# First phase's attention: values as weights, division on GpSimd, scores five units ahead

**Profile.** One profiled execution on the slowest core, in us unless ns is written; L12 is line 12 of the kernel. 1 busy time (PEld: TensorE's weight loads), 2 busy tenths in 40 slices (PEclk: granted clock), 3 DMA queues, 4 the chain that ended last, 5 costly groups with the idle time before them and its releaser, 6 DMA issues.

```text
span 4029.2 us, 89895 instructions
## 1 busy us (share of the span) xinstructions
PE 3603.0 (89%) x31382; PEld 2357.0 (58%) x31382; DVE 2841.8 (71%) x6218; ACT 2005.0 (50%) x4602; POOL 1474.9 (37%) x1379
## 2 busy tenths in 40 slices
PE   5999999999999999947889889889898898898986
PEld 3555555555555555524666666666666666666665
DVE  3666666666666665648887887887878878878761
ACT  2444444444444444424565665655555646555552
POOL 2111111111111111124665565564645555646441
PEclk9999999999999999978999999999999999999986
DMA  2000000000000000021111111111111111111110
GB/s 113 1 16 0 16 0 16 0 16 0 0 16 0 16 0 16 0 80 25 34 35 21 50 27 34 37 34 42 35 21 50 27 34 43 29 42 35 21 42 6
DMA packets 298996, 104.09 MB, mean 26 GB/s; under 512 B 273264, under 2 KB 286832, under 8 KB 297840
## 3 DMA queue, kind: packets, MB, share of 16 engines
q1 hardware_dynamic: 298624, 99.33, 10.1%
HBM read 73.87 MB, written 25.95 MB: 25 GB/s over the span
## 4 chain that ended last, share of the span: by engine, by line
PE 25%; DVE 14%; ACT 8%; issue 7%; POOL 2%; DMA 0%; DVEq 0%; SPq 0%; ACTq 0%; POOLq 0%
DVE d_acc L1569 5%; PE d_ps L1971 3%; PE d_ps L2089 3%; PE d_ps L2108 3%; PE d_ps L1933 3%; PE d_ps L2074 2%; PE d_ps L1897 2%; DVE d_m L1580 1%; ACT d_on L1393 1%; DVE d_AT L1618 1%; PE d_ps L1950 1%; POOL d_qk L1185 1%; PE d_ps L1942 1%; PE d_ps L2084 1%; ACT d_acc L1315 1%
## 5 line engine op out<-in xcount | busy, mean ns | idle before, releaser
L242 POOL TENSOR_TENSOR f_qk<-f_m 128x512 f32<-128x512 f32 x128 | 162.9, 1272 | 1288.8 <-DVE f_m L431 1288.8
L1569 DVE SCALAR_TENSOR_TENSOR d_acc<-d_ps,d_cw,d_acc 128x511 f32<-128x511 f32 (+2 forms) x594 | 438.5, 743 | 64.4 <-ACT d_acc L1315 50.4
L1897 PE MATMUL d_ps<-d_xnT,d_wqkv 128*128 128x512 f32 x792 | 405.9, 638 | 12.4 <-DVE d_acc L1569 10.2
L330 ACT ACTIVATE f_pr<-f_sm,f_nb,f_qsc 128x256 f32<-128x256 f32 (+1 forms) x512 | 289.1, 566 | 160.9 <-DVE f_nb L468 159.0
L731 PE MATMUL f_ps<-f_m,f_w 128*128 128x512 f32 (+1 forms) x704 | 308.6, 594 | 14.5 <-DVE f_m L512 14.5
L1350 ACT ACTIVATE d_m<-d_qk 128x512 f32<-128x512 f32 x130 | 81.6, 628 | 402.8 <-POOL d_qk L1185 402.8
L462 DVE CUSTOM_DVE_ANT_0 f_sm<-f_ps,f_mask 128x256 f32<-128x256 f32 (+1 forms) x512 | 179.8, 387 | 134.6 <-PE f_ps L638 128.8
L1190 POOL TENSOR_TENSOR d_rn<-d_ss,d_mhalf 128x8 f32<-128x8 f32 x129 | 222.6, 1726 | 139.2 <-DVE d_ss L1590 138.4
L663 PE MATMUL f_ps<-f_v,f_pT 128*128 128x64 f32 x1792 | 237.1, 273 | 19.3 <-DVE f_pT L476 19.3
L731 PEld LDWEIGHTS f_ps<-f_m,f_w 128*128 128x128 f32 (+1 forms) x704 | 131.3, 188 | 188.8 <-issue 185.0
L663 PEld LDWEIGHTS f_ps<-f_v,f_pT 128*128 128x128 f32 x1792 | 219.8, 191 | 37.1 <-DVE f_pT L476 26.4
(11 more groups left out here) (216 smaller groups left out, 8871.4 us busy)
## 6 DMA issues: line engine op xcount, KB each, us to landing
d_wqkv<-in_dwqkv SPq DMA_DIRECT2D x33, 768.0 KB, 4.3
blocks_scratch<-d_LT SPq DMA_DIRECT2D x128, 64.0 KB, 2.0
d_T<-inverse_scratch SPq DMA_DIRECT2D x128, 64.0 KB, 2.3
f_xin<-in_x SPq DMA_DIRECT2D x9, 512.0 KB, 4.3
d_xnT<-xnT_scratch SPq DMA_DIRECT2D x9, 512.0 KB, 4.9
xnT_scratch<-f_xT SPq DMA_DIRECT2D x8, 512.0 KB, 3.4
gate_scratch<-f_gate SPq DMA_DIRECT2D x8, 512.0 KB, 2.7
d_xnG<-xnT_scratch SPq DMA_DIRECT2D x8, 512.0 KB, 3.6
```

Source lines behind the costliest of these rows:

```text
L330: nc.scalar.activation(pr[:, u % AHEAD, j, k0:], sm[:, u % AHEAD, j, k0:], ACT.Exp, bias=nb[:, u % AHEAD, j:j + 1], scale=qsc[:, 0, w, h:h ...
L1569: V.scalar_tensor_tensor(out=a[:, k:], in0=ps[:, CV_BANK[n], 0:T - k], scalar=cw[:, X, s * CT + t, TAPS - 1 - k:TAPS - k], in1=a[:, k:], o ...
L1897: last = mm(ps[:, CV_BANK[n], :], wqkv[:, X, k, t * P:(t + 1) * P], xnT[:, k, :], start=k == 0, stop=k == KC - 1)
```

**Timings so far.**

- time, median of 3 runs: 4029.97 us (4029.56 to 4031.91)
- the profiled execution: its own time, its span: 4031.0 us, 4029.2 us
- mean granted TensorE clock: 0.965
- busy: TensorE, VectorE, ScalarE, GpSimd: 89%, 71%, 50%, 37% of the span
- one attention stretch, 925.7 to 957.8 us: 32.1 us: TensorE busy 30.9, VectorE 23.7, ScalarE 19.7, GpSimd 0.0; granted clock 1.00
- the projection behind it, 957.8 to 965.4 us: 7.6 us: TensorE busy 7.6

**Task.**

```python
def local_attention(q, k, v):            # HEADS = 8, DIM_HEAD = 64, WINDOW = 128
    ...
    sim = jnp.einsum('bhwid,bhwjd->bhwij', bq, bk)      # each window looks at itself and the one before
    mask = (i < j) | (i > j + WINDOW) | (j == -1)
    sim = jnp.where(mask, -jnp.finfo(sim.dtype).max, sim)
    attn = jax.nn.softmax(sim, axis=-1)
    out = jnp.einsum('bhwij,bhwjd->bhwid', attn, bv)
    return out.reshape(b, h, n, d)

def _layer(x, ...):
    h = shift_token(x)
    q, k, v = jnp.split(h @ wqkv, 3, axis=-1)
    q = l2norm(q) * qs
    k = l2norm(k) * ksc
    q, k = rotary_xpos(q, k)
    o = local_attention(q, k, v)
    x = x + o @ wo
    ...                                  # layer norm, gated feed-forward with exact gelu
    return x

x_in = x
xn = _layernorm(x)
s = delta_rule_branch(xn)                # second phase
g = silu(_L0_ffn_ref(xn, ...))           # first phase: DEPTH = 2 layers
out = x_in + s * g
```

**Modification.** In `weigh_v` the values become the weights (128 rows, 64 columns) and the transposed probabilities move (128 columns); the two heads of a pair land in partitions 0 to 63 and 64 to 127 of PSUM, already transposed, in bank 6 or 7 by the window's parity. `transpose_o`, `osb` and `window_out` go; ScalarE copies `oT` straight from those banks, one window later than before. The division by the row sums is made on the probabilities: VectorE takes the reciprocal of two row sums per unit (`row_sums`), and GpSimd multiplies the unit's probabilities in place before they are transposed. Scores and maxima are made 5 units ahead instead of 3, with 5 buffers for probabilities and 3 for masked scores. The row maxima are accumulated into a PSUM column, and scores now wait for the scaled maxima (`nb_rdy`) instead of the masked scores.

```diff
--- before.py
+++ after.py
@@ -29,7 +29,10 @@
 TURN = ((1, 0), (1, 1), (0, 0), (0, 1), (1, 2), (0, 2), (0, 3), (1, 3))
 DVE_TURN = (3, 5, 7)
 WARM = 2
-AHEAD = 3
+AHEAD = 5
+NSM = 3
+LATE = 1
+NPR = 5
 UP_BANK = (4, 6, 0)
 
 
@@ -89,14 +92,12 @@
     qsc = sb("qsc", [P, 2, NT, FH])
     qT = sb("qT", [P, PAIRS, T])
     kT = sb("kT", [P, PAIRS, T])
-    sm = sb("sm", [P, AHEAD, 2, 2 * P])
-    pr = sb("pr", [P, AHEAD, 2, 2 * P])
-    mx = sb("mx", [P, AHEAD, 2])
-    nb = sb("nb", [P, AHEAD, 2])
+    sm = sb("sm", [P, NSM, 2, 2 * P])
+    pr = sb("pr", [P, NPR, 2, 2 * P])
+    nb = sb("nb", [P, NSM, 2])
     rsum = sb("rsum", [P, NT, FH])
     rinv = sb("rinv", [P, NT, FH])
     pT = sb("pT", [P, 2, 4, P])
-    osb = sb("osb", [P, 2, INNER])
     oT = sb("oT", [P, PAIRS, T])
     xc, xsq = m1, m2
     std = sb("std", [P, T])
@@ -141,8 +142,7 @@
     pT_rdy = sem("pT_rdy")
     o_ps = sem("o_ps")
     ri_rdy = sem("ri_rdy")
-    o_rdy = sem("o_rdy")
-    oT_ps = sem("oT_ps")
+    pn_rdy = sem("pn_rdy")
     oT_rdy = sem("oT_rdy")
     wo_ps = sem("wo_ps")
     x1_rdy = sem("x1_rdy")
@@ -248,11 +248,19 @@
                 pool.sem_inc(passed, 1)
                 nc.gpsimd.memset(hh[:, FULL, :], 0.0).then_inc(zw_rdy, 1)
 
+                for u in range(NT * PAIRS):
+                    w, h = u // PAIRS, 2 * (u % PAIRS)
+                    k0 = P if w == 0 else 0
+                    pool.wait_ge(ri_rdy, 1 + it * NT * PAIRS + u + 1)
+                    pu = pr[:, u % NPR, :, k0:]
+                    nc.gpsimd.tensor_tensor(pu, pu, rinv[:, w, h:h + 2].rearrange("p (j o) -> p j o", o=1)
+                                            .to_broadcast([P, 2, 2 * P - k0]), ALU.mult).then_inc(pn_rdy, 1)
+
     def evac_oT(act, it, w):
-        act.wait_ge(oT_ps, 1 + it * NT + w + 1)
+        act.wait_ge(o_ps, 1 + it * NT * PAIRS + PAIRS * (w + 1))
         if w == 0:
             act.wait_ge(wo_ps, 1 + it * KC)
-        nc.scalar.activation(oT[:, :, w * P:(w + 1) * P], ps[:, 7, :].rearrange("p (a t) -> p a t", a=PAIRS),
+        nc.scalar.activation(oT[:, :, w * P:(w + 1) * P], ps[:, 6 + w % 2, :].rearrange("p (a t) -> p a t", a=PAIRS),
                              ACT.Copy).then_inc(oT_rdy, 1)
 
     @block.scalar
@@ -321,17 +329,18 @@
                 for u in range(NT * PAIRS):
                     w = u // PAIRS
                     act.wait_ge(nb_rdy, 1 + it * NT * PAIRS + u + 1)
-                    act.wait_ge(pT_ps, 1 + it * NT * PAIRS + max(0, u - AHEAD + 1))
+                    act.wait_ge(pT_ps, 1 + it * NT * PAIRS + max(0, u - NPR + 1))
                     k0 = P if w == 0 else 0
                     for j in range(2):
                         h = 2 * (u % PAIRS) + j
                         if u == 0 and j == 0:
-                            act.wait_ge(o_rdy, 1 + it * NT)
-                        nc.scalar.activation(pr[:, u % AHEAD, j, k0:], sm[:, u % AHEAD, j, k0:], ACT.Exp,
-                                             bias=nb[:, u % AHEAD, j:j + 1], scale=qsc[:, 0, w, h:h + 1],
+                            act.wait_ge(ri_rdy, 1 + it * NT * PAIRS)
+                        nc.scalar.activation(pr[:, u % NPR, j, k0:], sm[:, u % NSM, j, k0:], ACT.Exp,
+                                             bias=nb[:, u % NSM, j:j + 1], scale=qsc[:, 0, w, h:h + 1],
                                              accum_out=rsum[:, w, h:h + 1]).then_inc(pr_rdy, 1)
-                    if u % PAIRS == PAIRS - 1 and w > 0:
-                        evac_oT(act, it, w - 1)
+                    if u % PAIRS == LATE and w > 1:
+                        evac_oT(act, it, w - 2)
+                evac_oT(act, it, NT - 2)
                 evac_oT(act, it, NT - 1)
                 table(it, 2, ACT.Sqrt)
 
@@ -456,16 +465,18 @@
                     w = u // PAIRS
                     k0 = P if w == 0 else 0
                     dve.wait_ge(sc_ps, 1 + it * NT * PAIRS + u + 1)
-                    dve.wait_ge(pr_rdy, 1 + it * NT * FH + max(0, 2 * (u - AHEAD + 1)))
+                    dve.wait_ge(pr_rdy, 1 + it * NT * FH + max(0, 2 * (u - NSM + 1)))
                     dve.sem_inc(passed, 1)
                     for j in range(2):
                         nc.vector.tensor_tensor_reduce(
-                            out=sm[:, u % AHEAD, j, k0:], in0=ps[:, 2 * (u % 2) + j, k0:2 * P],
+                            out=sm[:, u % NSM, j, k0:], in0=ps[:, 2 * (u % 2) + j, k0:2 * P],
                             in1=mask[:, k0:], scale=1.0, scalar=-3e38, op0=ALU.add, op1=ALU.max,
-                            accum_out=mx[:, u % AHEAD, j:j + 1]).then_inc(sm_rdy, 1)
+                            accum_out=ps[:, 2 * (u % 2) + j, 2 * P:2 * P + 1]).then_inc(sm_rdy, 1)
                     dve.wait_ge(sm_rdy, 1 + it * NT * FH + 2 * u + 2)
                     h = 2 * (u % PAIRS)
-                    nc.vector.tensor_tensor(nb[:, u % AHEAD, :], mx[:, u % AHEAD, :], qsc[:, 1, w, h:h + 2],
+                    nc.vector.tensor_tensor(nb[:, u % NSM, :].rearrange("p (j o) -> p j o", o=1),
+                                            ps[:, 2 * (u % 2):2 * (u % 2) + 2, 2 * P:2 * P + 1],
+                                            qsc[:, 1, w, h:h + 2].rearrange("p (j o) -> p j o", o=1),
                                             ALU.mult).then_inc(nb_rdy, 1)
 
                 def evac_pT(u):
@@ -477,26 +488,22 @@
                                           ps[:, 4 + u % 2, :].rearrange("p (j k t) -> p j k t", j=2, k=2)[:, :, k0:, :]
                                           ).then_inc(pT_rdy, 1)
 
-                def window_out(w):
-                    dve.wait_ge(pr_rdy, 1 + it * NT * FH + FH * (w + 1))
-                    nc.vector.reciprocal(rinv[:, w, :], rsum[:, w, :]).then_inc(ri_rdy, 1)
-                    dve.wait_ge(ri_rdy, 1 + it * NT + w + 1)
-                    dve.wait_ge(o_ps, 1 + it * NT * PAIRS + PAIRS * (w + 1))
-                    dve.wait_ge(oT_ps, 1 + it * NT + max(0, w - 1))
-                    nc.vector.tensor_tensor(osb[:, w % 2, :].rearrange("p (h d) -> p h d", h=FH),
-                                            ps[:, 6, :].rearrange("p (h d) -> p h d", h=FH),
-                                            rinv[:, w, :].rearrange("p (h o) -> p h o", o=1)
-                                            .to_broadcast([P, FH, DH]), ALU.mult).then_inc(o_rdy, 1)
+                def row_sums(u):
+                    w, h = u // PAIRS, 2 * (u % PAIRS)
+                    dve.wait_ge(pr_rdy, 1 + it * NT * FH + 2 * u + 2)
+                    nc.vector.reciprocal(rinv[:, w, h:h + 2], rsum[:, w, h:h + 2]).then_inc(ri_rdy, 1)
 
                 U = NT * PAIRS
                 for u in range(AHEAD):
                     masked_max(u)
+                    if u >= 2:
+                        row_sums(u - 2)
                 for u in range(U):
+                    if u + 3 < U:
+                        row_sums(u + 3)
                     evac_pT(u)
                     if u + AHEAD < U:
                         masked_max(u + AHEAD)
-                    if u % PAIRS == PAIRS - 1:
-                        window_out(u // PAIRS)
 
                 if l == 0:
                     dve.wait_ge(xT_rdy, 1 + b * KC + KC)
@@ -631,7 +638,7 @@
                         pe.wait_ge(qkT_rdy, 1 + (it + 1) * (2 * NT - len(DVE_TURN)))
                         pe.wait_ge(qkT_dve, 1 + (it + 1) * len(DVE_TURN))
                     else:
-                        pe.wait_ge(sm_rdy, 1 + it * NT * FH + 2 * (u - 1))
+                        pe.wait_ge(nb_rdy, 1 + it * NT * PAIRS + u - 1)
                     k0 = P if w == 0 else 0
                     for j in range(2):
                         rows = slice(j * DH, (j + 1) * DH)
@@ -641,12 +648,12 @@
 
                 def transpose_p(u):
                     w = u // PAIRS
-                    pe.wait_ge(pr_rdy, 1 + it * NT * FH + 2 * u + 2)
+                    pe.wait_ge(pn_rdy, 1 + it * NT * PAIRS + u + 1)
                     pe.wait_ge(pT_rdy, 1 + it * NT * PAIRS + max(0, u - 1))
                     for j in range(2):
                         for k in range(1 if w == 0 else 0, 2):
                             last = nc.tensor.transpose(ps[:, 4 + u % 2, (2 * j + k) * P:(2 * j + k + 1) * P],
-                                                       pr[:, u % AHEAD, j, k * P:(k + 1) * P], ident[:, :])
+                                                       pr[:, u % NPR, j, k * P:(k + 1) * P], ident[:, :])
                     last.then_inc(pT_ps, 1)
 
                 def weigh_v(u):
@@ -654,24 +661,15 @@
                     pe.wait_ge(pT_rdy, 1 + it * NT * PAIRS + u + 1)
                     if u == 0:
                         pe.wait_ge(v_rdy, 1 + it * NT + NT)
-                    if a == 0:
-                        pe.wait_ge(o_rdy, 1 + it * NT + w)
+                    if a == 0 and w >= 2:
+                        pe.wait_ge(oT_rdy, 1 + it * NT + w - 1)
                     k0 = 1 if w == 0 else 0
```

(27 more changed lines are left out.)

**Outcome.** Change in run time: -1.8%.

The changed kernel takes 3952.86 us, median of 4 runs (3952.33 to 3960.21), beside 4030.94 us for the kernel before (the three runs of the table before and one more, 4029.56 to 4036.22): a ratio of 0.9815 (95% interval 0.9804 to 0.9827), or 78 us less. The profiled execution is the longest of the four, 3960.21 us by its own time.

What follows compares the result with a forecast made beforehand. The prediction took TensorE to set the pace in the attention stretch; savings of 5.4 and 0.5 us less about 1 us for a late start net 4.9 us, times 16: 78 us, giving 3952 us, 8 in 10 between 3910 and 3992.

Steps and rivals of the forecast that it cites:

- The later start: Start of the attention stretch: first copy of transposed probabilities waits behind two more score maxima and four reciprocals, costing about 1 us.
- TensorE is the pace: Attention stretch, passed 16 times: TensorE sets the pace, four pairs of heads taking 9.17 us before the change.
- The product, guessed at 0.65 us between 0.5 and 0.9: Value product on TensorE, turned around: 0.65 us per unit expected, from about 0.95 to 1.0 us before.
- A unit of 1.85 us: Attention unit after the change: TensorE's 2.29 us falls to about 1.8, plus 0.05 us for two engines in step.
- the 0.05 us for TensorE and VectorE being in step: Allowance added to each attention unit because VectorE at 1.65 us runs close behind TensorE at about 1.8.
- VectorE at 1.65 us a unit: VectorE in the attention stretch: 1.48 us a unit plus about 0.16 us for a reciprocal of two numbers.
- GpSimd's division fits beneath: Attention stretch: GpSimd's division, 1.05 us per unit, fits beneath the pace of the other engines.
- The five units ahead: Attention pipeline: making scores five units ahead covers the latency of GpSimd's division; no separate size given.
- The sum: Attention pass: savings of 5.4 and 0.5 us less about 1 us, net 4.9 us, times 16: 78 us.
- the full units: Attention pass: 12 full units save about 0.45 us each, 5.4 us.
- the last window's transposes: Output transposes of the last window, behind the attention stretch: removing them saves another 0.5 us.
- The strongest way to the other side: GpSimd's pass, slowed from 1.05 to 2.44 us by VectorE, paces every attention unit: 4070 us; chance given only as little.

**Why the prediction was right.**

It gave 3952 us, and 3952.86 were measured. The time fell by 1.85%, and the main cause is the turned value product: with it alone turned back the kernel took 4000.6 us, a ratio to the kernel before of 0.9935 instead of 0.9815. A pass of attention went from 103.94 to 99.21 us; 2.78 us of these 4.74 hang on the turned product, 1.96 on the rest of the change. With the product turned back, most of that rest is seen where the output transposes had been, which had taken 0.54 us of TensorE's time in each of three windows and 0.44 in the last; and the wait of 0.38 us in a window for a copy behind VectorE's scaling is gone as well. The later start takes part of it back. No run isolates these.

The mechanism was right. That the forecast is within 1 us of the median is luck: several terms were off by about a tenth of a microsecond a unit, with opposite signs. Point by point:

- **TensorE is the pace.** Right. In four full units of the changed kernel it is busy for 7.23 of 7.23 us.
- **The product, guessed at 0.65 us between 0.5 and 0.9.** It takes 0.59 us, down from 0.94. It is fast because the two heads of a pair land in different halves of the array's columns: their instructions start in pairs, 0.007 us apart. With both written to the same half, the same eight instructions start 0.109 us apart, take 1.02 us, and the kernel takes 4033 us, all of the gain gone. The prediction named both the halves and the lighter weights and did not tell them apart. The lighter weights bring next to nothing, 0.109 us an instruction against 0.112 in the old form, although twice as many columns stream. In that run the second head also overwrote the first head's place in PSUM, and no run separates that. The Trainium skill, page "TensorEngine Tiling (Array Packing)", section "Performance Considerations", recommends, where the free dimension of the moving operand is 64, to swap the stationary and the streaming operand and to tile the columns by two. The table of theoretical speedup in the section "Overview" of that page of the Trainium skill gives up to 2x for such a dimension. The runs agree with the direction, and give 1.6 times over the old form (0.94 to 0.59 us) and 1.7 times over the same form without the second half (1.02 to 0.59 us).
- **A term that was missing: the transposes.** The prediction left the time for scores and transposes as it was, and the transposes grew from 0.50 to 0.58 us a unit. The product's first instruction starts 0.20 us after the last transpose instead of 0.11. It does so wherever the value product has narrow weights, in two halves or in one (0.58 us), and not where the weights are wide, in the kernel before and with the product turned back (0.50 and 0.49 us). So it comes with the turned form and not with the two halves; which part of the form brings it is not shown, since the number of moving columns changes with the weights. The same page of the Trainium skill, section "Tiling Modes", says that changing the tiling mode drains TensorE; that is a possible reason, and no run isolates it.
- **A unit of 1.85 us.** 1.81 measured. The product was 0.06 us better than guessed and the transposes 0.08 us worse, and the 0.05 us for TensorE and VectorE being in step was not needed. The errors nearly cancelled.
- **VectorE at 1.65 us a unit.** 1.70 us: the row maxima now go to a PSUM column, at 142 ns each instead of 83. Off the path by 0.1 us.
- **GpSimd's division fits beneath.** Right, at 1.04 us per unit; with the division left out the kernel took 3951.5 us.
- **The five units ahead, passed over in half a sentence.** They are a condition of the result. With three units ahead, the changed kernel took 4087 us, slower than before the change. In the kernel before, five ahead gained nothing and cost 30 us.
- **The sum.** It put 5.4 us a pass on the full units, 0.5 on the last window's transposes and 1 against them for the later start, 4.9 in all. Measured, TensorE's busy time in the attention stretch fell by 5.17 us, the projection by 0.38, and the idle time in the stretch grew by 0.82: 4.73. The first and the last of these are not cut quite as the forecast's terms. Its unit of 2.29 us before the change held, unnamed, the wait of 0.38 us in a window for the copy behind VectorE's scaling.
- **The strongest way to the other side,** GpSimd slowed by VectorE beside it to 2.44 us: not seen, and no row shows such a time for this shape. The division takes 1040 ns beside a busy VectorE, and a multiplication of the same shape took 1046 ns in the kernel before.

**What to carry to other kernels.**

When a product moves few columns against full-width weights, turn it around and place neighbours in different halves of PSUM's partitions. Check that they do land in different halves: narrow weights in one half were slower here than wide ones (1.02 against 0.94 us for the same product). Read the operation ahead of the product too: here the transposes gave back 0.08 us of the 0.35 gained. A step moved to an idle engine costs nothing only if the pipeline is deep enough for its latency, so the move and the depth are one change, and are judged together.

**What the runs showed of the hardware that was not expected.**

- Order did not matter for the overlap of the two halves: with four instructions in a row for one half and then four for the other, eight took 0.60 us; with two in a row, 0.59 us. In both traces they start in pairs, 0.013 and 0.007 us apart; with all eight in one half they start singly, 0.109 us apart.
- With the changed kernel three units ahead, a wait of 1.93 us on TensorE was followed by a fall of the granted clock from 1.00 to 0.50 (2.4 to 1.2 GHz) in eight of the first 15 passes and not in the others (it stayed at 1.00 after the wait at 1176.69 us). Each full fall cost some 3.5 us. In the kernel before with five units ahead, a wait of 1.0 us was followed by a shorter fall in two of 15 passes, at 1.65 us each. In the changed kernel, whose waits at that place are 0.87 us at most, the granted clock rounds to 1.00 in all of the first 15 passes.
- A read of VectorE's accumulator takes 142 ns into PSUM and 83 ns into SBUF.
